# Keys and values of grouped attention computed transposed, with streams of all 512 tokens

**Profiler page.** How to read it: one execution, slowest core, us unless ns; L and a number is a source line. 1 busy time by engine, 2 the same in 40 slices (tenths; PEclk the granted TensorE clock), 3 DMA queues, 4 the chain that set the end, 5 groups by cost and what they waited for, 6 DMA issues and landing times.

```text
span 1183.3 us, 19535 instructions
## 1 busy us (share of the span) xinstructions
PE 1152.6 (97%) x6030; PEld 970.3 (82%) x6030; DVE 847.8 (72%) x2062; ACT 650.4 (55%) x1493; POOL 456.3 (39%) x378
## 2 busy tenths in 40 slices
PE   7889999989999999999999999999999999999998
PEld 6767888777888888888888888888888877788886
DVE  6668876987667676676766866767667688677655
ACT  3633442337666666665855765766666577443421
POOL 3515543554333432522622532344343150245422
PEclk8999999999999999999999999999999999999999
DMA  5102211101101100200200100110010020022101
GB/s 191 45 27 66 68 62 45 45 10 37 45 11 36 46 10 9 70 9 0 62 27 0 44 35 9 35 44 9 24 56 9 1 63 1 27 81 67 48 18 54
DMA packets 24810, 45.76 MB, mean 39 GB/s; under 512 B 2880, under 2 KB 3136, under 8 KB 24768
## 3 DMA queue, kind: packets, MB, share of 16 engines
q1 hardware_dynamic: 23904, 43.92, 12.3%
q10 hardware_dynamic: 864, 1.31, 0.3%
HBM read 43.12 MB, written 2.10 MB: 38 GB/s over the span
## 4 chain that ended last, share of the span: by engine, by line
PE 89%; DVE 7%; POOL 1%; issue 1%; ACT 1%; DMA 0%; POOLq 0%; DVEq 0%; ACTq 0%
PE bank L1115 18%; PE bank L1117 17%; PE bank L1116 17%; PE bank L1123 16%; PE bank L1126 8%; PE bank L1359 6%; PE bank L1273 2%; PE bank L1272 2%; DVE xn_tmp L857 1%; PE bank L1135 1%; PE bank L1335 1%; DVE stats L851 1%; DVE xn_lo L863 1%; POOL rstd L545 1%; DVE f_off L926 0%
## 5 line engine op out<-in xcount | busy, mean ns | idle before, releaser
L602 POOL TENSOR_TENSOR rq_cos<-rq_cos,rq_sin 128x512 f32<-128x512 f32 x64 | 82.6, 1291 | 377.3 <-DVE rq_sin L1051 377.3
L800 ACT ACTIVATE prob<-prob,nmax 128x128 f32<-128x128 f32 (+3 forms) x256 | 143.1, 559 | 87.3 <-DVE nmax L1072 86.6
L752 ACT ACTIVATE prob<-prob,rec 128x128 f32<-128x128 f32 (+3 forms) x256 | 140.9, 556 | 12.2 <-DVE rec L1096 12.1
L557 POOL TENSOR_TENSOR f_val<-f_val,f_sgn 128x512 f32<-128x512 f32 x59 | 76.2, 1292 | 179.5 <-DVE f_val L931 179.5
L1115 PE MATMUL bank<-xn_hi,wgu_lo 128*128 128x512 f32 x352 | 137.6, 391 | 2.0 <-DVE f_z L914 0.9
L1117 PE MATMUL bank<-xn_hi,wgu_hi 128*128 128x512 f32 x352 | 137.0, 389 | 0.0
L1116 PE MATMUL bank<-xn_lo,wgu_hi 128*128 128x512 f32 x352 | 137.0, 389 | 0.0
L1080 DVE TENSOR_TENSOR pt_lo<-bank,pt_hi 128x512 fp32r<-128x512 f32 x160 | 110.1, 689 | 17.8 <-ACT pt_hi L809 12.7
L809 ACT ACTIVATE pt_hi<-bank 128x512 fp32r<-128x512 f32 x160 | 93.1, 592 | 48.7 <-PE bank L1359 48.6
L1115 PE MATMUL bank<-xn_hi,wq_lo 128*128 128x512 f32 x256 | 102.8, 401 | 1.9 <-DVE v_lo L1028 1.9
L1072 DVE CUSTOM_DVE_ANT_0 prob<-bank,tab_m 128x256 f32<-128x256 f32 (+2 forms) x192 | 104.3, 543 | 0.0
(11 more groups left out here) (146 smaller groups left out, 3106.1 us busy)
## 6 DMA issues: line engine op xcount, KB each, us to landing
raw<-weights SPq DMA_DIRECT2D x149, 256.0 KB, 2.7
out<-x SPq DMA_DIRECT2D x7, 256.0 KB, 2.0
x<-x ACTq DMA_DIRECT2D x4, 256.0 KB, 6.0
x<-x SPq DMA_DIRECT2D x4, 256.0 KB, 6.0
tab_q<-rope_q SPq DMA_DIRECT2D x1, 512.0 KB, 3.8
tab_k<-rope_k SPq DMA_DIRECT2D x1, 512.0 KB, 4.6
tab_m<-masks SPq DMA_DIRECT2D x1, 384.0 KB, 5.1
raw<-weights ACTq DMA_DIRECT2D x1, 256.0 KB, 6.8
```

Source lines behind the costliest of these rows:

```text
L752: act.activation(prob[k % 2][:, h, 0:w], prob[k % 2][:, h, 0:w], ACT.Copy, scale=rec[:, k, h:h + 1]).then_inc(norm_done, 1)
L800: act.activation(prob[k % 2][:, h, 0:w], prob[k % 2][:, h, 0:w], ACT.Exp, bias=nmax[:, k, h:h + 1], scale=-1.0, accum_out=esum[:, k, h:h + ...
```

**Timings so far.**

| what | before |
|---|---|
| median of 3 runs | 1186.34 us (1185.94 to 1186.4) |
| the profiled execution, its own time | 1185.11 us |
| the profiled execution, its span | 1183.3 us |
| PE busy | 1152.6 us (97%) |
| PEld busy | 970.3 us (82%) |
| DVE busy | 847.8 us (72%) |
| ACT busy | 650.4 us (55%) |
| POOL busy | 456.3 us (39%) |
| PE's share of the chain that ended last | 89% |

**Reference program.**

```python
x = x + attn_a(layernorm(x))      # one head of 128
x = x + ffn(layernorm(x))         # 1376 wide, truncated to whole numbers
x = x + attn_b(layernorm(x))      # the change is here
x = x + ffn(layernorm(x))

# attn_b: 32 query heads, 8 key/value heads of 128, for each of the 2 sequences
q = (h @ wq.T).reshape(bsz, 512, 32, 128).transpose(0, 2, 1, 3)
k = (h @ wk.T).reshape(bsz, 512, 8, 128).transpose(0, 2, 1, 3)
v = (h @ wv.T).reshape(bsz, 512, 8, 128).transpose(0, 2, 1, 3)
q = q * cos + rotate_half(q) * sin
k = k * cos + rotate_half(k) * sin
k, v = repeat each key/value head 4 times
scores = q @ k.T / sqrt(128)
# rows from 107 on: keys before 35 scaled by 0.5, keys 35 to 106 by 1.5
scores = scores * scale + causal
out = softmax(scores) @ v
return out.transpose(0, 2, 1, 3).reshape(bsz, 512, 4096) @ wo.T
```

**Change tried.** The weights of keys and values are now held still, one 128x128 tile for each of 4 chunks, and the normalised tokens of a whole sequence (512 columns) stream past. The key comes out transposed in bank 0 and is rotated with the query's tables as the queries are; the value comes out transposed in bank 1, is copied to `vT` by ACT, transposed by PE (`vt`) into bank 2 and split there. The four `kv` steps of a unit are now halves of the two products. The key's own table and its load are gone. The tables of order of all engines are written anew for attention B; those of PE are shown, those of the others are left out here, as are the host's layout of the weights and the table.

```diff
         assert place[0] <= after_inner
 
         place[0] = after_inner
-        wkv_hi = sb("wkv_hi", [P, CK, 2 * P], F32R)
-        wkv_lo = sb("wkv_lo", [P, CK, 2 * P], F32R)
+        wkv_hi = sb("wkv_hi", [P, 2, CK, P], F32R)
+        wkv_lo = sb("wkv_lo", [P, 2, CK, P], F32R)
         prob1 = sb("prob1", [P, GH, 4 * P])
         rq_cos = sb("rq_cos", [P, 2, 512])
         rq_sin = sb("rq_sin", [P, 2, 512])
         v_lo = sb("v_lo", [P, NB, TB, P], F32R)
 
-        rk_cos = xn_tmp[:, 0, :].rearrange("p (t d) -> p t d", t=TB)
-        rk_sin = xn_tmp[:, 1, :].rearrange("p (t d) -> p t d", t=TB)
+        rk_cos, rk_sin = xn_tmp[:, 0, :], xn_tmp[:, 1, :]
         assert place[0] <= top and small_end <= nc.sbuf_usable_end
         causal = tab_m[:, 0:512]
...
         PE_UNIT = [
-            ("kv", 1, 0), ("s", 0, (0, 0)), ("s", 0, (0, 1)), ("pv", -1, (2, 2)), ("kv", 1, 1),
-            ("s", 0, (0, 2)), ("t", -1, (3, 0)), ("t", -1, (3, 1)), ("kv", 1, 2), ("y", -1, 2),
-            ("pv", -1, (3, 0)), ("t", -1, (3, 2)), ("s", 0, (0, 3)), ("pv", -1, (3, 1)), ("kv", 1, 3),
-            ("s", 0, (1, 0)), ("t", -1, (3, 3)), ("pv", -1, (3, 2)), ("q", 1, (0, 0)), ("s", 0, (1, 1)),
-            ("ln", 0, ("t", 3, 0)), ("t", 0, (0, 0)), ("pv", -1, (3, 3)), ("s", 0, (1, 2)),
-            ("ln", 0, ("t", 3, 1)), ("q", 1, (0, 1)), ("s", 0, (1, 3)), ("pv", 0, (0, 0)), ("y", -1, 3),
-            ("s", 0, (2, 0)), ("q", 1, (1, 0)), ("ln", 0, ("t", 3, 2)), ("kt", 1, 0), ("s", 0, (2, 1)),
-            ("t", 0, (1, 0)), ("q", 1, (1, 1)), ("q", 1, (2, 0)), ("s", 0, (2, 2)), ("s", 0, (2, 3)),
-            ("t", 0, (1, 1)), ("ln", 0, ("t", 3, 3)), ("pv", 0, (1, 0)), ("q", 1, (2, 1)), ("pv", 0, (1, 1)),
-            ("s", 0, (3, 0)), ("y", 0, 0), ("s", 0, (3, 1)), ("y", 0, 1), ("t", 0, (2, 0)), ("s", 0, (3, 2)),
-            ("t", 0, (2, 1)), ("s", 0, (3, 3)), ("q", 1, (3, 0)), ("q", 1, (3, 1)), ("pv", 0, (2, 0)),
-            ("t", 0, (2, 2)), ("pv", 0, (2, 1)),
+            ("s", 0, (0, 0)), ("s", 0, (0, 1)), ("kv", 1, 0), ("kv", 1, 1), ("pv", -1, (2, 2)), ("kv", 1, 2),
+            ("s", 0, (0, 2)), ("t", -1, (3, 0)), ("t", -1, (3, 1)), ("y", -1, 2), ("s", 0, (0, 3)),
+            ("pv", -1, (3, 0)), ("kv", 1, 3), ("t", -1, (3, 2)), ("s", 0, (1, 0)), ("pv", -1, (3, 1)),
+            ("ln", 0, ("t", 3, 0)), ("t", -1, (3, 3)), ("q", 1, (0, 0)), ("s", 0, (1, 1)), ("pv", -1, (3, 2)),
+            ("t", 0, (0, 0)), ("pv", -1, (3, 3)), ("s", 0, (1, 2)), ("ln", 0, ("t", 3, 1)), ("q", 1, (0, 1)),
+            ("pv", 0, (0, 0)), ("s", 0, (1, 3)), ("y", -1, 3), ("s", 0, (2, 0)), ("q", 1, (1, 0)), ("vt", 1, 0),
+            ("ln", 0, ("t", 3, 2)), ("s", 0, (2, 1)), ("q", 1, (1, 1)), ("t", 0, (1, 0)), ("s", 0, (2, 2)),
+            ("t", 0, (1, 1)), ("q", 1, (2, 0)), ("s", 0, (2, 3)), ("q", 1, (2, 1)), ("ln", 0, ("t", 3, 3)),
+            ("pv", 0, (1, 0)), ("s", 0, (3, 0)), ("pv", 0, (1, 1)), ("y", 0, 0), ("s", 0, (3, 1)), ("y", 0, 1),
+            ("t", 0, (2, 0)), ("s", 0, (3, 2)), ("t", 0, (2, 1)), ("q", 1, (3, 0)), ("s", 0, (3, 3)),
+            ("q", 1, (3, 1)), ("pv", 0, (2, 0)), ("t", 0, (2, 2)), ("pv", 0, (2, 1)),
         ]
...
         PE_FIRST = [
-            ("kv", 0, 0), ("q", 0, (0, 0)), ("ln", 0, ("t", 2, 5)), ("kv", 0, 1), ("q", 0, (0, 1)),
-            ("q", 0, (1, 0)), ("q", 0, (1, 1)), ("kv", 0, 2), ("ln", 0, ("t", 2, 6)), ("ln", 0, ("t", 2, 7)),
-            ("kv", 0, 3), ("q", 0, (2, 0)), ("q", 0, (2, 1)), ("kt", 0, 0), ("q", 0, (3, 0)), ("q", 0, (3, 1)),
+            ("q", 0, (0, 0)), ("ln", 0, ("t", 2, 5)), ("q", 0, (0, 1)), ("kv", 0, 0), ("q", 0, (1, 0)),
+            ("q", 0, (1, 1)), ("kv", 0, 1), ("ln", 0, ("t", 2, 6)), ("ln", 0, ("t", 2, 7)), ("kv", 0, 2),
+            ("q", 0, (2, 0)), ("q", 0, (2, 1)), ("kv", 0, 3), ("q", 0, (3, 0)), ("q", 0, (3, 1)), ("vt", 0, 0),
         ]
...
@@ -437,7 +433,7 @@
         def w_parts(j):
 
             if j < 2:
-                return tuple(w[:, 2 * j:2 * j + 2, :].rearrange("p c d -> p (c d)") for w in (wkv_hi, wkv_lo))
+                return tuple(w[:, j].rearrange("p c d -> p (c d)") for w in (wkv_hi, wkv_lo))
             if j < 6:
                 return tuple(w[:, j - 2].rearrange("p c d -> p (c d)") for w in (wq_hi, wq_lo))
             return wo_hi[:, j - 6, :], wo_lo[:, j - 6, :]
@@ -591,10 +587,10 @@
                     gu_lo(1, 0, 0)
                 elif what == "w":
                     split_lo(lo_b + B_PER * g + arg + 1, arg % B_RAW, *w_parts(arg))
-                elif what == "kv_out" and arg == 1:
-
-                    pool.wait_ge(kv_rot, 2 * u + 2)
-                    pool.tensor_tensor(rk_cos, rk_cos, rk_sin, ALU.add).then_inc(kv_rope, 1)
+                elif what == "k_rot":
+
+                    pool.wait_ge(k_rot, u + 1)
+                    pool.tensor_tensor(rk_cos, rk_cos, rk_sin, ALU.add).then_inc(k_rope, 1)
                 elif what == "q" and arg[1] == 1:
                     h = arg[0]
 
@@ -771,19 +767,21 @@
                         need(act, y_done, TB * u)
                     split_hi(arg % B_RAW, ld_b[arg % B_RAW], 32 * g + 16 * (arg // B_RAW + 1),
                              w_parts(arg)[0])
-                elif what == "kv_out":
-                    half = arg
-                    act.wait_ge(kv_done, 2 * u + half + 1)
+                elif what == "vT":
+                    act.wait_ge(kv_done, 2 * u + 2)
+                    need(act, vt_done, u)
+                    act.activation(vT[:], bank[1][:], ACT.Copy).then_inc(vT_done, 1)
+                elif what == "v":
+                    act.wait_ge(vt_done, u + 1)
 
                     if not (isinstance(u, int) and u < 2):
-                        act.wait_ge(pv_done, PAIRS * (u - 2) + TRI[3] + 2 * half + 2)
-                    act.activation(v_hi[:, b, 2 * half:2 * half + 2, :],
-                                   bank[half][:].rearrange("p (t n) -> p t n", t=2)[:, :, P:2 * P],
-                                   ACT.Copy).then_inc(vh_done, 1)
-                elif what == "kt":
-                    act.wait_ge(kt_done, u + 1)
-                    act.activation(k1_hi[:, b, 0:P], bank[2][:, 0:P], ACT.Copy)
-                    act.activation(k2_hi[:, b, P:SEQ], bank[2][:, P:SEQ], ACT.Copy).then_inc(kh_done, 1)
+                        act.wait_ge(pv_done, PAIRS * (u - 1))
+                    act.activation(v_hi[:, b].rearrange("p t d -> p (t d)"), bank[2][:], ACT.Copy)\
+                       .then_inc(vh_done, 1)
+                elif what == "k":
+                    act.wait_ge(k_rope, u + 1)
+                    act.activation(k1_hi[:, b, 0:P], rk_cos[:, 0:P], ACT.Copy)
+                    act.activation(k2_hi[:, b, P:SEQ], rk_cos[:, P:SEQ], ACT.Copy).then_inc(kh_done, 1)
                 elif what == "q_out":
                     h = arg
                     act.wait_ge(q_sum, GH * u + h + 1)
@@ -1009,32 +1007,30 @@
                         ln_center(n, t)
                     elif stage == "c":
                         ln_rest(n, t)
-                elif what == "kv_out":
-                    half = arg
-                    ps = bank[half][:].rearrange("p (t n) -> p t n", t=2)
-                    ts = slice(2 * half, 2 * half + 2)
-
-                    dve.wait_ge(vh_done, 2 * u + half + 1)
-                    if half == 0:
-
-                        need(dve, kt_done, u)
-                        if isinstance(u, int) and u == 0:
-                            dve.wait_ge(ln_tr, 3 * NT)
-                    dve.tensor_tensor(rk_cos[:, ts, :], ps[:, :, 0:P], tab_k[:, 0, ts, :], ALU.mult)
-                    dve.tensor_tensor(rk_sin[:, ts, 0:P // 2], ps[:, :, P // 2:P],
-                                      tab_k[:, 1, ts, 0:P // 2], ALU.mult)
-                    dve.tensor_tensor(rk_sin[:, ts, P // 2:P], ps[:, :, 0:P // 2],
-                                      tab_k[:, 1, ts, P // 2:P], ALU.mult).then_inc(kv_rot, 1)
-                    dve.tensor_tensor(v_lo[:, b, ts, :], ps[:, :, P:2 * P],
-                                      v_hi[:, b, ts, :].bitcast(F32), ALU.subtract).then_inc(v_done, 1)
-                elif what == "kt":
+                elif what == "k_rot":
+                    half = P // 2
+
+                    dve.wait_ge(kv_done, 2 * u + 1)
+                    need(dve, kh_done, u)
+                    if isinstance(u, int) and u == 0:
+                        dve.wait_ge(ln_tr, 3 * NT)
+                    dve.tensor_tensor(rk_cos, bank[0][:], tab_q[:, 0, :], ALU.mult)
+                    dve.tensor_tensor(rk_sin[0:half, :], bank[0][half:P, :], tab_q[half:P, 1, :], ALU.mult)
+                    dve.tensor_tensor(rk_sin[half:P, :], bank[0][0:half, :], tab_q[0:half, 1, :], ALU.mult)\
+                       .then_inc(k_rot, 1)
+                elif what == "v":
+                    dve.wait_ge(vh_done, u + 1)
+                    dve.tensor_tensor(v_lo[:, b].rearrange("p t d -> p (t d)"), bank[2][:],
```

(79 more changed lines are left out.)

**Estimate beforehand.** The prediction took attention B to be bound by PE. Savings of 3.8 us (stream) and 1.0 us (first unit) made 4.8 us, taken as 4.3 us for short waits: 1182.0 us, range 1178.5 to 1186.0 us.

**Outcome.** Change in run time: -0.99%.

| what | before | after |
|---|---|---|
| median | 1186.37 us (1185.94 to 1187.2, 4 runs) | 1174.86 us (1173.68 to 1175.68, 4 runs) |
| the profiled execution, its own time | 1185.11 us | 1175.68 us |
| the profiled execution, its span | 1183.3 us | 1173.6 us |

The ratio is 0.9901, with a 95% interval of 0.9884 to 0.9919: the kernel got 11.5 us faster by the medians, 9.7 us by the spans of the two profiles. What follows explains the 9.7 us that the traces hold.

A forecast was written before the change was run, and what follows sets the result against it.

The forecast's parts named there:

- PE's stream is shorter, by 3.8 us: Attention B's kv steps: six matmuls of 512 columns replace twelve of 256, saving 0.06 us in each of 64 steps.
- nothing but the length of the stream counts: Attention B's loop: PE, busy 99.91 of 100 us, sets the time by its matmul stream, unless the new order makes it wait.
- the four transposes of the key become four of the value: Transposes on PE in attention B: the swap from key to value was claimed to change nothing on PE.
- some new steps will meet short waits: New steps in attention B: short waits were to lower the gain from 4.8 to 4.3 us.
- 1 us comes back in the first unit: First unit: the query product, waiting 1.89 us, would wait for the key's rotation alone; about 1 us regained.
- DVE's rotation in one block might hold up the row minima: Strongest opposite case: PE waits about 0.4 us in each of 16 units, 6.4 us, giving 1188.9 us; slower by over 0.2%: 0.12.

**Why the prediction was wrong.**

The prediction had the direction, and 1182.0 us (1178.5 to 1186.0); measured were 1174.86 us. It forecast 4.3 us, and 11.5 came by the medians, 9.7 by the spans. Below, a unit is the work on one key/value head and sequence, 16 in all; the times of its steps are distances between the starts of PE's matmuls.

**That PE's stream is shorter, by 3.8 us: right, and near in size.** It read a pitch of 1.43 us for twelve matmuls of 256 columns and 1.37 us for six of 512. In the new kernel issued with 256 columns again, all else kept, a unit of 46.99 us took 47.31 us: 0.32 us a unit, about 5 us over the units, 4.5 us in the span and 2.9 us in the median. The four steps of keys and values themselves gave 0.25 us a unit where 0.24 was forecast; the rest was in the steps next to them.

**That nothing but the length of the stream counts, because PE is busy for 99.91 of 100 us: wrong, and this is the step that failed.** A unit got 0.654 us shorter, and 0.33 of it is not the length of the streams. PE lost time in front of some steps without showing as idle: its matmuls overlap in the profile, and where the weights of one had to wait for another engine, it or the matmul behind it started up to 0.2 us too late while PE still counted as busy. There were four such places.

- A product with the values met DVE's writing of its rounded remainder. That step took 0.89 us, now 0.70, while the query step that moved in front of it went from 1.39 to 1.46 us: 0.11 us a unit. Of two variants of the kernel before that differ in nothing but the place of this query step, the one with it in front took 48.07 us a unit and the other 48.19, 0.12 us.
- The four transposes of the key waited for DVE to empty their PSUM bank of an output product, by adding it to x: the step ahead of them and they took 1.54 + 0.40 us, now 1.39 + 0.36, 0.19 us a unit. In a variant of the kernel before, with that addition done earlier and nothing else changed, they took 1.38 + 0.38 us.
- In every second unit the first product of keys and values waited for its new weights, until POOL had split them: the step ahead of it took 1.00 us where it takes 0.78 in the other units, and the first step of the product 1.53 where it takes 1.43. That is 0.14 us a unit in the mean. In the new kernel two score steps stand ahead of it, and the wait is gone. The weight load started 0.15 us after the split in six cases out of six; no run took this wait away alone.
- A query product waited for the key: 0.04 to 0.05 us a unit. With POOL's sum of the key left out (the key is then only its cosine part), that product won 0.04 us in the kernel before.

Together these are 0.48 us a unit. A new wait of the same kind, for the rounded remainder at the first product with the values, takes back 0.07 to 0.08 us, and other steps, longer by at most 0.02 us each, the rest.

**That the four transposes of the key become four of the value "which changes nothing on PE": wrong.** They and the step ahead of them are 0.19 us a unit cheaper. The timelines show what changed on DVE in front of the addition that frees their bank: before, a query's rotation and the second batch of key and value work, 2.1 + 1.15 us, now the key's split, 1.3 us, with the rotation moved behind. DVE, which was late there, now waits 1.06 us for PE. The engine that the profile names was no safe guide: it put 8 of 14 of these waits down to POOL's sum of the key, and with the sum left out the two steps still took 1.52 + 0.40 us. With PE's order of before and all else new they took 1.39 + 0.35 us, in a kernel in which PE idled elsewhere.

**That some new steps will meet short waits, 0.5 us in all: there are some, but fewer than went.** Over 304 to 946 us the weight loads were idle for named engines for 9.3 us before (3.8 + 3.3 + 2.2) and 6.0 after (3.4 + 2.6). Another 5.6 us before had no engine's name, the waits for the key and for the new weights, and are gone after.

**That 1 us comes back in the first unit: wrong.** The wait of the first query product did shrink, from 1.89 to 0.88 us, and the transposes of the key, which had waited 1.0 us, are gone from there. But the transposes of the normalised tokens waited 2.4 us for DVE (0.72 and 1.67) where it was 1.2, a score step 1.21 us for a row minimum where it was 0.76, and the transposes of probabilities up to 0.61 us. From 235 to 290 us PE's waits sum to 5.2 us before and 5.6 after. The first output product of unit 0 starts at 285.64 us, before it was 285.56.

**That DVE's rotation in one block might hold up the row minima: it didn't in the units that follow each other.** Between 304 and 946 us PE itself shows no wait, before or after the change; after it only its weight loads wait, 0.2 to 0.3 us each, and none for a row minimum. But an order that doesn't fit costs far more than the 6.4 us of that fear: the same new computation with PE's table of order left as it was took 1209.4 us, 35 us more than the new kernel, and waited for the rounded remainder and for probabilities.

So the main cause of the outcome is in two halves of the 0.654 us a unit: streams of 512 columns in the place of 256, 0.32 us (shown by undoing them alone), and hidden waits in front of PE's weight loads, 0.33 us net. Of these waits 0.12 us (the product with the values) and 0.17 to 0.18 us (the bank of the transposes) were each taken away alone in variants of the kernel before, seen in their steps; 0.14 us (the new weights) is read from the starts alone. The halves are those of the units in the profiled executions; in the medians, whose runs lie 2 to 3 us apart, undoing the streams cost 2.9 of the 11.5 us. The gain by the medians is 1.8 us larger than by the spans, as the two profiled executions lie on opposite sides of their medians: 1185.11 us is 1.3 us under 1186.37, and 1175.68 us is 0.8 us over 1174.86.

**What to carry to other kernels.**

Where a pipelined engine is shown busy at 100%, measure the distance between equal marks and between the steps, and compare each with its clean pitch, unit by unit and not only in the median, which hides what happens in every second unit. An excess of 0.1 to 0.2 us in a step can be a wait (or, here, the place behind a group of transposes), and the row of the weight loads shows the idle time. The same gap may be blamed on the wrong one of two engines that finish close together, or on none; the end of each candidate against the start of the load, or taking one away, shows it. And here an order table for one engine could not be changed without the tables of the others: a single swap on DVE removed a real wait of 0.18 us a unit and yet made the unit 0.55 us longer (48.19 against 47.64 us), as it made the softmax late.

**What the runs showed of the hardware.**

- A float32r matmul of 256 columns has a clean pitch of 0.120 us, one of 512 columns 0.227 us, at the full granted clock (2.4 GHz). Two of the short ones take 0.240 us for the columns of a long one, 13 ns more. For 384 matmuls fewer that is 5.0 us, as an estimate from these pitches; undoing the change of width alone cost 4.5 us in the span and 2.9 us in the median.
- The matmul behind a group of transposes has a pitch of 0.31 us and not 0.23 (503.45 to 503.76 us before). There are ten such places in a unit before and after, so the new order only moves them, as the table of steps shows for kv and y 2 and for the pair q (3, 0) and s (3, 3), 2.15 us both times.
- A weight load that had to wait cost PE 0.1 us though PE never showed idle (the successor came after 0.33 and not 0.23 us in the rows at 504.00 us).
- A weight load that had waited started 0.05 to 0.12 us after the end of DVE's addition before (14 of 14) and 0.15 to 0.16 us after the end of POOL's split (6 of 6).
